# Sampling places computed in steps between other work, and gather slots at a shifted address

## The diff under test

- The 26 place instructions no longer wait for each other back to back. They are a generator: each call issues one instruction, and the wait for it stands ahead of the next call. A semaphore of their own counts them.
- Image 0: two instructions after each group of the first stage from group 32 on. ScalarE computes the masks of image 0 after group 30 instead of after the loop. Its loop and VectorE's are written out instead of being hardware loops.
- Image 1: one instruction after every other tap of the gather stage, from tap 18 to tap 68. The signal that image 1's places are there comes after tap 70.
- A tile of 80 floats (320 bytes per partition) is put ahead of the tiles of the gather stage, so `patch`, `blend`, `samp` and `cres` start 320 bytes later.

```diff
         s2 = ExitStack()
+        sb("pad_to_512", [P, 80], F32, s2)
         patch = sb("patch", [P, SLOTS, PATCH], F32, s2)
...
-                with act.Fori(ZLAG, GROUPS - 1) as i:
+                for i in range(ZLAG, GROUPS - 1):
                     deviation(i + 1)
                     shift(i - ZLAG)
                     pad(i)
+                    if i == IMG_GROUPS + 2 * ZLAG:
+                        masks(0)
                 shift(GROUPS - 1 - ZLAG)
                 pad(GROUPS - 1)
-                masks(0)
...
+                PLACE_STEPS = 26
...
-                        link(nc.vector.tensor_tensor(p, om[:, tiles, a:2 * TAPS:2], grid[:], ALU.add))
+                        nc.vector.tensor_tensor(p, om[:, tiles, a:2 * TAPS:2], grid[:], ALU.add).then_inc(place_steps, 1)
+                        yield
+                        dve.wait_ge(place_steps, b * PLACE_STEPS + (steps := steps + 1))
...
+                def advance(places, count):
+                    for _ in range(count):
+                        next(places, None)
+
+                places = [sample_places(b) for b in range(B)]
+                for i in range(GROUPS):
+                    normalise(i, i % 2)
+                    if i >= ZLAG + 2:
+                        offsets_out(i - ZLAG - 2)
+                    if i > IMG_GROUPS + 2 * ZLAG + 1:
+                        advance(places[0], 2)
+                offsets_out(GROUPS - 2 - ZLAG)
+                advance(places[0], PLACE_STEPS + 1)
...
-                sample_places(0)
-
                 dve.wait_ge(om_copied, GROUPS)
                 nc.vector.memset(bnmv[:], 0.0).then_inc(places_done, 1)
-                sample_places(1)
-                nc.vector.memset(bnscale[:], 0.0).then_inc(places_done, 1)
                 for t in range(TAPS_ALL):
                     blends(t)
+                    if t >= 2 * TAPS and t % 2 == 0 and t // 2 - TAPS <= PLACE_STEPS:
+                        advance(places[1], 1)
+                    if t // 2 - TAPS == PLACE_STEPS and t % 2 == 0:
+                        nc.vector.memset(bnscale[:], 0.0).then_inc(places_done, 1)
```

More of the change, by code:

```diff
@@ L298, in build_metaformer @@
         places_done = sem("places_done")
+        place_steps = sem("place_steps")
         dve1 = sem("dve1")
@@ L792, in offsets_out @@
                     nc.vector.tensor_copy(om[:, bass.ds(i * GT, GT), :], om_ps).then_inc(om_copied, 1)
[L794 to L811, removed]
+                PLACE_STEPS = 26
                 def sample_places(b):
+                    steps = 0
                     dve.wait_ge(masks_done, b + 1)
@@ L831, in sample_places @@
-                    link(nc.vector.tensor_tensor(lo[:, 0], lo[:, 0], mask[:, tiles], ALU.mult))
-                    link(nc.vector.tensor_tensor(hi[:, 0], hi[:, 0], mask[:, tiles], ALU.mult))
+                        nc.vector.tensor_tensor(p, om[:, tiles, a:2 * TAPS:2], grid[:], ALU.add).then_inc(place_steps, 1)
+                        yield
+                        dve.wait_ge(place_steps, b * PLACE_STEPS + (steps := steps + 1))
+                        nc.vector.tensor_scalar(p, p, -1.0, float(W), ALU.max, ALU.min).then_inc(place_steps, 1)
@@ new lines, in sample_places @@
+                        yield
+                        dve.wait_ge(place_steps, b * PLACE_STEPS + (steps := steps + 1))
+                        nc.vector.tensor_copy(ints[:], p).then_inc(place_steps, 1)
+                        yield
+                        dve.wait_ge(place_steps, b * PLACE_STEPS + (steps := steps + 1))
+                        nc.vector.tensor_copy(f, ints[:]).then_inc(place_steps, 1)
+                        yield
+                        dve.wait_ge(place_steps, b * PLACE_STEPS + (steps := steps + 1))
@@ new lines, in sample_places @@
+                        nc.vector.tensor_tensor(tmp[:], f, p, ALU.is_gt).then_inc(place_steps, 1)
+                        yield
+                        dve.wait_ge(place_steps, b * PLACE_STEPS + (steps := steps + 1))
+                        nc.vector.tensor_tensor(f, f, tmp[:], ALU.subtract).then_inc(place_steps, 1)
+                        yield
+                        dve.wait_ge(place_steps, b * PLACE_STEPS + (steps := steps + 1))
+                        nc.vector.tensor_scalar(f, f, float(W - 1), None, ALU.min).then_inc(place_steps, 1)
@@ new lines, in sample_places @@
+                        yield
+                        dve.wait_ge(place_steps, b * PLACE_STEPS + (steps := steps + 1))
+                        nc.vector.tensor_tensor(hi[:, a], p, f, ALU.subtract).then_inc(place_steps, 1)
+                        yield
+                        dve.wait_ge(place_steps, b * PLACE_STEPS + (steps := steps + 1))
+                        nc.vector.tensor_scalar(lo[:, a], hi[:, a], -1.0, 1.0, ALU.mult, ALU.add).then_inc(place_steps, 1)
+                        yield
@@ new lines, in sample_places @@
+                        dve.wait_ge(place_steps, b * PLACE_STEPS + (steps := steps + 1))
+                    nc.vector.scalar_tensor_tensor(tmp[:], flo[:, 0], float(ENT_X), flo[:, 1], ALU.mult, ALU.add).then_inc(place_steps, 1)
+                    yield
+                    dve.wait_ge(place_steps, b * PLACE_STEPS + (steps := steps + 1))
+                    nc.vector.tensor_scalar(index[:, tiles], tmp[:], float(b * ENT_Y * ENT_X + ENT_X + 1), None, ALU.add).then_inc(place_steps, 1)
+                    yield
@@ new lines, in sample_places @@
+                    dve.wait_ge(place_steps, b * PLACE_STEPS + (steps := steps + 1))
+                    nc.vector.tensor_tensor(lo[:, 0], lo[:, 0], mask[:, tiles], ALU.mult).then_inc(place_steps, 1)
+                    yield
+                    dve.wait_ge(place_steps, b * PLACE_STEPS + (steps := steps + 1))
+                    nc.vector.tensor_tensor(hi[:, 0], hi[:, 0], mask[:, tiles], ALU.mult).then_inc(place_steps, 1)
+                    yield
+                    dve.wait_ge(place_steps, b * PLACE_STEPS + (steps := steps + 1))
@@ L833, in sample_places @@
                     for c in range(CORNERS):
                         wy, wx = (hi if c % 2 else lo)[:, 0], (hi if c // 2 else lo)[:, 1]
-                        link(nc.vector.tensor_tensor(weight[:, tiles, :, c], wy, wx, ALU.mult))
+                        nc.vector.tensor_tensor(weight[:, tiles, :, c], wy, wx, ALU.mult).then_inc(place_steps, 1)
+                        yield
+                        dve.wait_ge(place_steps, b * PLACE_STEPS + (steps := steps + 1))
+                    assert steps == PLACE_STEPS
```

## The program it belongs to

```python
om = _conv3x3(x, w_off, b_off)
offset = jnp.concatenate([om[:, :9], om[:, 9:18]], axis=1)
mask = jax.nn.sigmoid(om[:, 18:27])
dy = offset[:, 0::2]
dx = offset[:, 1::2]
...
py = dy + (hh - 1.0)[None, None, :, None] + ky[None, :, None, None]
px = dx + (ww - 1.0)[None, None, None, :] + kx[None, :, None, None]
sampled = _bilinear_gather(x, py, px)
sampled = sampled * mask[:, None]
out = jnp.einsum('bckhw,ock->bohw', sampled, w_dcn.reshape(Co, Ci, 9))
```

## The kernel as it stood

| | before |
|---|---|
| time, median of 3 runs | 3387.34 us (3386.28 to 3392.96) |
| profiled execution: time | 3391.53 us |
| profiled execution: span | 3389.6 us |
| TensorE busy | 2843.2 us (84%) |
| VectorE busy | 2566.2 us (76%) |
| ScalarE busy | 1612.8 us (48%) |
| GpSimd busy | 1815.2 us (54%) |
| mean DMA rate | 298 GB/s |

### Profiler output for the unedited kernel

The page is one execution under the profiler, slowest core; times in us unless marked ns, Lnnn a source line. Parts: engine busy times, 40 slices in busy tenths (PEclk is TensorE's granted clock), DMA queues, the critical chain, the costliest instruction groups (busy, mean ns, idle before and its releaser), DMA issues.

```text
span 3389.6 us, 52298 instructions
## 1 busy us (share of the span) xinstructions
PE 2843.2 (84%) x14193; PEld 2134.8 (63%) x14193; DVE 2566.2 (76%) x8017; ACT 1612.8 (48%) x3249; POOL 1815.2 (54%) x1908
## 2 busy tenths in 40 slices
PE   1999699999999999999999999655553999999954
PEld 1666376666666667666667676333333888888844
DVE  2666799999999999999999999677773444444456
ACT  0444355555555555555555555565551232222234
POOL 0000177676767777777777776177775444444410
PEclk6999899999999999999999999677776999999978
DMA  5566399999999999999999999444434767777789
GB/s 161 177 180 179 130 389 410 408 405 406 404 404 405 402 403 405 403 403 404 404 404 404 403 402 384 148 148 134 144 117 136 218 215 211 217 212 215 216 315 386
DMA packets 333036, 1009.47 MB, mean 298 GB/s; under 512 B 44492, under 2 KB 66764, under 8 KB 332716
## 3 DMA queue, kind: packets, MB, share of 16 engines
q0 software_dynamic: 215808, 759.59, 56.9%
q1 hardware_dynamic: 117036, 247.65, 23.7%
HBM read 859.65 MB, written 147.42 MB: 297 GB/s over the span
## 4 chain that ended last, share of the span: by engine, by line
DMA 35%; PE 25%; DVE 16%; ACT 9%; issue 7%; POOL 6%; SPq 2%; ACTq 0%; POOLq 0%; DVEq 0%
DMA patch<-patch_table,index 28%; PE banks L1363 8%; DVE banks L850 7%; PE banks L1353 6%; PE banks L1195 6%; DVE blend L850 4%; POOL patch L516 4%; DMA out_y<-res 3%; POOL patch_table L527 3%; DMA patch_table<-tok,to_row 2%; ACT banks L615 2%; PE banks L1344 2%; ACT tok L686 1%; ACT hid L725 1%; PE banks L1284 1%
## 5 line engine op out<-in xcount | busy, mean ns | idle before, releaser
L516 POOL DMA_INDIRECT patch<-patch_table,index x1296 | 1215.2, 938 | 894.3 <-DVE bnmv L864 401.3
L1249 PE MATMUL banks<-samp,wdcn 128*128 128x256 f32 x5184 | 1227.0, 380 | 0.0
L850 DVE SCALAR_TENSOR_TENSOR banks<-patch,weight,banks 128x256 f32<-128x256 f32 x2592 | 1118.4, 483 | 82.0 <-ACT banks L615 40.7
L1249 PEld LDWEIGHTS banks<-samp,wdcn 128*128 128x128 f32 x5184 | 935.5, 190 | 100.6
L615 ACT ACTIVATE banks<-patch,weight 128x256 f32<-128x256 f32 x1296 | 619.1, 478 | 713.6 <-DMA patch<-patch_table,index 517.6
L1236 PE MATMUL banks<-ident,blend 128*128 128x128 f32 x2592 | 479.2, 294 | 139.6 <-DVE blend L850 107.3
L850 DVE SCALAR_TENSOR_TENSOR blend<-patch,weight,banks 128x256 f32<-128x256 f32 x1296 | 561.0, 474 | 0.0
L1236 PEld LDWEIGHTS banks<-ident,blend 128*128 128x128 f32 x2592 | 262.8, 141 | 448.0 <-issue 337.8
L544 POOL DMA_INDIRECT results<-yrow,dest_i x320 | 306.8, 959 | 346.7 <-DVE yrow L1100 269.8
L527 POOL DMA_INDIRECT patch_table<-tok,to_row x288 | 293.0, 1017 | 185.5 <-DVE to_row L1038 104.2
L622 ACT ACTIVATE samp<-banks 128x512 f32<-128x512 f32 x648 | 374.5, 578 | 12.6 <-PE banks L1249 12.0
(11 more groups left out here) (164 smaller groups left out, 2331.5 us busy)
## 6 DMA issues: line engine op xcount, KB each, us to landing
wexp<-in_experts SPq DMA_DIRECT2D x80, 641.0 KB, 4.2
xrow<-patch_table SPq DMA_DIRECT2D x160, 258.0 KB, 2.8
ygot<-results SPq DMA_DIRECT2D x72, 512.0 KB, 7.2
patch_table<-xn SPq DMA_DIRECT2D x48, 576.0 KB, 3.4
patch<-patch_table,index POOLq DMA_INDIRECT x1296, 9.0
xin<-in_x SPq DMA_DIRECT2D x48, 384.0 KB, 3.8
xx<-in_x SPq DMA_DIRECT2D x36, 512.0 KB, 5.0
out_y<-res SPq DMA_DIRECT2D x36, 512.0 KB, 6.4
```

The lines of the kernel that those rows point to most:

```text
L516: pool.indirect_dma_start(patch[:, n % SLOTS, :], None, table[0:ENTRIES], bass.IndirectOffsetOnAxis(ap=index[:, tile, k:k + 1], axis=0),). ...
L850: ins = nc.vector.scalar_tensor_tensor(blend[:, t % 2, j] if c == CORNERS - 1 else acc, patch[:, n % SLOTS, c * C:(c + 1) * C], weight[:, ...
L1249: last = nc.tensor.matmul(cv_ps[g % 2][:, m], wdcn[:, h, k, m * P:(m + 1) * P], samp[:, t % 2, h], start=(k == 0 and h == 0 and m == 0), s ...
```

## Expected

The prediction took the DMA engines to bound the long gather stage, with VectorE 4% behind. Its sum was 3387 - 15 - 1 + 10 + 6 - 37 = 3350 us, range 3305 to 3392 us with 8 chances in 10.

## Timing with the edit

Faster: a run takes 1.2% less time than it did.

| | before | after |
|---|---|---|
| time, median | 3387.93 us (3386.28 to 3392.96, 4 runs) | 3349.36 us (3345.07 to 3350.33, 4 runs) |
| ratio to before | 1 | 0.9881 (95% interval 0.9864 to 0.9898) |
| span of the profiled execution | 3389.6 us | 3348.4 us |
| VectorE busy | 2566.2 us | 2551.7 us |
| gathers issued from 1000 to 1500 us | 384 | 393 |

The kernel became 1.2% faster, some 39 us. In the two profiled executions the stage's end moved by 41.1 us and the span by 41.2 us, so all of it comes from before that point.

The account below looks back on a forecast made before the run.

Parts of the forecast that it names:

- What bounds the gather stage: Long gather stage: DMA engines bound it at 404 GB/s; VectorE only 4% behind, 2.49 us of work per tap against 2.60.
- The size of the address's gain, 37 us: Gather stage: aligned slots could cut a gather from 1.302 to 1.245 us at best, 74 us; half taken, 37 us.
- The early start, worth 15 us: Start of the gather stage: without the second image's steps ahead, the first blend comes at about 406.7 instead of 421.7 us.
- The first image's steps, moved into the first stage, give 1 us: End of the first stage: these steps were already hidden behind the last offset groups, so moving them gives about 1 us.
- The first stage loses 6 us: First stage: two steps per group cost 13 groups some 0.4 us each; with two more ScalarE table switches, 6 us.
- The second image's steps, one after every other tap of the gather stage, cost 10 us: Gather stage: about 20 us of steps between 52 taps, VectorE having 6 us to spare; slots cushion part, 10 us charged.

## Afterwards

### Why the prediction was right, and which steps of it missed

The main cause of the measured outcome is the address of the gather slots. With the 320 bytes of padding alone the kernel took 3353.82 us, ratio 0.989 to before; with the whole change it takes 3349.36 us, ratio 0.9881; with the steps alone it took 3388.66 us, ratio 0.9992, which can't be told from no change. Moving the slots by 320 bytes, with the other tiles at the same remainder by 512 as before, gave 3353.63 us. In the same set of runs the kernel before took 3389.58 us. That the sum, 3350 us, lies within 1 us of the measured time is luck: what the steps win and what they cost were both taken too large, which cancels, and the largest term was a half taken without a reading.

- **What bounds the gather stage: right.** The forecast had the DMA engines as the bound, VectorE 4% behind. With the slots moved a gather takes 1.272 us instead of 1.302 (393 instead of 384 issued in 500 us), the DMA share stays 1.02, and the whole stage shortens with it: 0.030 us times 1296 gathers is 39 us. With the padding alone the stage's end came 39.3 us earlier in the trace, and the time fell by 36 us.
- **The size of the address's gain, 37 us: right in its value by luck, as it was half of a bound and not a reading.** The forecast took half of the 74 us between the old pace and the next limit. No row of the kernel before shows the price of the address. What stopped the gain wasn't that next limit (1.245 us) but the DMA engines still.
- **The early start, worth 15 us, because VectorE no longer computes the second image's places before the first blend: mis-sized, it is worth about 8.** The forecast counted how much earlier the first blend comes (14.4 us in the change). In a stage that the DMA engines bound, only the time in which they stood still can be won. With only the second image's steps moved, one after every eighth tap, and the slots at the old address, the first blend came 14.3 us earlier than before, but the result statistics after tap 13 came 7.4 us earlier and the stage's end 8.1 us. (The time fell by more, from 3390.33 to 3378.09 us; in the traces the part behind that stage, where nothing was changed, took 1256.6 us instead of 1261.8.) The rest had never been lost: before, the ten gathers that the slots hold were issued by 414.3 us, and VectorE, which began at 421.7 us, took the first 14 taps in 33.0 us, 2.36 us a tap, where patches for one land in 2.60. Counted from the release of the gathers, the statistics after tap 13 came 8.5 us sooner with the thin steps and 8.6 us with the dense ones. The stand of GpSimd in the old profile, 8.64 us, was the number to take.
- **The first image's steps, moved into the first stage, give 1 us: wrong.** Gathers are released at 401.4 us instead of 400.7. The release waits for the last offsets, and these come later. With the steps alone, whose first stage is the same text, the release came at 406.3 us, and in the kernels that leave the first stage as it was between 399.9 and 402.2, so one trace tells this only to some us.
- **The first stage loses 6 us, 0.4 us in each of 13 groups: about the right size, wrong reason.** From the first to the last group's normalising it took 342.7 us before and 346.7 after (348.1 with the steps alone, 342.2 to 343.8 in the five others that leave the first stage as it was). But a pair of steps mostly fits into the 1.20 us in which VectorE waited for TensorE. The groups of the written-out loops took 6.63 us instead of 6.56 long before the first step was placed, which makes some 2 us over 30 groups; with the hardware loops kept they took 6.56. The group with the mask and its table switches took 8.14 us, 1.6 more. The last five groups, among them those with the four long weight steps, took 33.9 us where five at 6.56 take 32.8. Which of the two written-out loops, ScalarE's or VectorE's, makes the 0.07 us wasn't tried.
- **The second image's steps, one after every other tap of the gather stage, cost 10 us: right in kind, too large.** VectorE is busy 140.00 of 140 us there and the rate falls to 395 GB/s. With the old slots and only these steps moved, the lead over the kernel before fell from 9.2 to 5.3 us over the stretch, but 2.3 us of it came back by 880 us, and 7.4 us were left at the stage's end: a cost of 1.8 us. With the cheaper gathers of the whole change VectorE has less to spare: the lead over the kernel with padding alone fell from 9.5 us after tap 13 to 0.9 us at 593 us and was 1.9 us at the stage's end, a cost of 7.7 us.

So the steps' own sum, 15 and 1 won against 10 and 6 lost, came out near nought as forecast (1.0 us at the stage's end with the steps alone, 1.9 us with the padding), since what they win and what they cost were both taken too large.

The page "DMA: Bandwidth & Descriptors" of the Trainium skill, under "How a descriptor splits into AXI transactions", says that a descriptor is cut into transactions of 256 bytes that start at multiples of 256, and that one which starts elsewhere first fetches from the boundary below, bytes which cost time and aren't used. It tells this of what is fetched, while here the target of a gather is concerned. The runs agree with the boundary: 64 bytes of padding, which bring the slots to a multiple of 256 but not of 512, gave 413 GB/s and 3354.86 us, as good as a multiple of 512. As an estimate from the page, a row of 4096 bytes that starts 192 past a boundary needs 17 transactions for 16, and 6 beats of 32 bytes more on 128, that is 4.7% more if time goes by beats. Measured is 1.302 for 1.272 us, 2.4%, and the measurement decides. That the extra bytes are the cause isn't shown; what is shown is that the address alone makes the difference.

### What to carry to other kernels

In a stage where the DMA engines are full, look at the addresses of the tiles that they fill: a tile allocated after small odd-sized ones may start off a multiple of 256 bytes, and here a few bytes of padding gave 1.1%, nearly all of the gain. An earlier start of such a stage is worth the time in which the transfers stood still, not the time by which the first compute instruction comes earlier. Work put between the steps of an engine that is 96% busy must be spread so thinly that each piece fits into what is free there: one step in eight taps kept the whole 8 us. One in two cost 1.8 us of 9.2 with the old slots, and 7.7 us of 9.5 once the gathers had become cheaper and VectorE had less to spare. Padding and thin steps together weren't run; as an estimate, their traces' 39.3 and 8.1 us would make 47 us, against the 41 of the change.

### What the hardware showed that wasn't expected

- The start of the target slots in SBUF changes the rate of an indirect DMA with rows of 4 KB: 404 GB/s at 192 bytes past a multiple of 256, 413 to 414 GB/s at a multiple of 256 or 512, at the same DMA share of 1.02.
- In the gather stage the rate falls by 1 to 2% at some point, from 409 to 404 GB/s with the old slots and from 419 to 413 with the new. The point moves: about 640 us in the kernel before, 680 us with the padding alone, 800 us with the whole change. The dense steps' lost time comes back in part while the higher rate lasts. Why it falls wasn't looked into.
- The rest of the kernel behind the gather stage took 1256.6 to 1256.9 us in three traces and 1260.7 to 1262.9 us in five, with the same instructions.
- The same work took 0.07 us more per group of 6.56 us when its loops were written out, in both kernels traced that had them so.
